# A two-layer graph network kernel on eight cores: another order of the first loads, and two idle matmuls moved

## The chip, the cores and the metric

The kernel runs on all 8 NeuronCores of one Trainium2 chip. Each core works on its own part of the batch and none talks to another. The metric is the device time of one execution in microseconds, and it is set by the slowest core.

## What is computed

32 graphs of 256 nodes with 256 features go through two layers, a graph attention layer (GAT) with one head and a masked multi-head attention layer with a gate. The change touches the beginning of the first layer:

```python
# x: (32, 256, 256) f32, adj: (32, 256, 256) int32, W: (256, 256), a: (512, 1)
h = jnp.maximum(_layernorm(x), 0.0)
Wh = jnp.matmul(h, W)
s_i = Wh @ a[:256, 0]
s_j = Wh @ a[256:, 0]
e = _leaky(s_i[:, :, None] + s_j[:, None, :])
e = jnp.where(adj > 0, e, -9e15)
attention = softmax(e, axis=1)
x = x + _leaky(einsum('bij,bjf->bif', attention, Wh))
...
h = jnp.maximum(_layernorm(x), 0.0)
q, k, v = h @ Wq.T, h @ Wk.T, h @ Wv.T            # 8 heads of 32
c = masked_softmax(q k^T / sqrt(32), adj) v
gate = sigmoid(concat([c, h]) @ Wg.T + bg)
x = x + gate * h + (1.0 - gate) * c
```

## The kernel before

Each core has four graphs (0 to 3) and all the weights. A graph's 256 nodes lie on the 128 partitions in two tiles. Every engine has its own program, written out by hand as a list of calls at the end of its block; semaphores join the programs. Nothing is scheduled by a planner: an engine works through its list in order, and an instruction that waits holds up all that stand behind it on that engine.

**SyncE** (from L808) issues all loads into one queue without waiting. Its list begins with x of graph 0, x of graph 1 (`load_graph`, L813), the attention vector a0 (`load_a0`, L819), the weight w0 (`load_w0`, L816), x of graph 2, the transposed adjacencies of graphs 0 and 1, and further weights. Each x, weight and adjacency of a graph is 256 KB; a0 is 2 KB.

**VectorE** (from L378) begins with `statistics(0, 0)` (mean and variance of graph 0, L452 and L456) and `normalise(0, 0)` (subtract the mean, cut at zero, L466, written to XN1), the same two for graph 1, and then `gat_vectors()` (L395). gat_vectors works out W a for both halves of a0 and writes the two results as two extra columns into the tile w0s, behind the 256 columns of w0. It needs w0 itself and the spread of a0 that TensorE leaves in a PSUM bank. Its end signals `wa_made`. Behind it stand the statistics of graph 2, the masks of graphs 0 and 1 and the column maxima of graph 0.

**TensorE** (from L132) first waits for the constants, then runs these calls, among others:

- `keep_warm(n, k)` (L157): n matmuls of an identity with 512 columns of it, into bank k. Their result is never read; I call them idle matmuls.
- `feature_transposes(g, k)` (L165): four transposes of XN1 of graph g. ScalarE copies the result to SBUF as HT (L616).
- `vector_rows(k)` (L172), the spread: one matmul with a single row of ones that copies the row a0 to all 128 partitions.
- `products(t, g, k)` (L185): tile t of graph g times w0, 256 columns for graph 0. The first waits for w0 and HT.
- `first_columns()` (L194): the two extra columns of graph 0's products, made apart since they need `wa_made`. ScalarE's product_out (L624) of graph 0 waits for them, and everything of graph 0 behind it.

A float32 matmul has two records in the trace, an idle matmul or a transpose one. The beginning of TensorE's list is

```python
pe.wait_ge(c_made, 7)
keep_warm(10, 0); feature_transposes(0, 0); vector_rows(1); products(0, 0, 2); feature_transposes(1, 3)
products(1, 0, 4); first_columns(); products(0, 1, 5); sibling_rows(0, 6); products(1, 1, 7)
```

Of the kernel before, what the change touches and what calls it, by code (L numbers as in the profile page):

```python
# [13 lines left out]
def gnn_kernel(nc: bass.Bass, x, adj, adjt, w0, a0, wq, wk, wv, wg, bg, out):  # L14
# [24 lines left out]
    with ctx:  # L39
# [93 lines left out]
        def _(pe):  # L133
            freed = {}

            def take(k, step, *signal):

                if k in freed:
                    pe.wait_ge(*freed[k])
                freed[k] = signal  # L140
                ring[step] = banks[k]
                return ring[step]
# [9 lines left out]
            def keep_warm(n, k):  # L152

                if k in freed:
                    pe.wait_ge(*freed[k])
                for _ in range(n):
                    pe.matmul(banks[k][:, :], identb[:, :], identb[:, :].rearrange("p (a c) -> p a c", a=1).broadcast_to([P, 4, P]),  # L157
                              start=True, stop=True)

            def feature_transposes(g, k):  # L160
                pe.wait_ge(ln_xn[0], g + 1)
                ps = take(k, ("h", g), h_out[g], 1)
                for f in range(FT):
                    for t in range(T):
                        last = pe.transpose(ps[:, f * N + t * P:f * N + (t + 1) * P], XN1[g % 2][:, t, f * P:(f + 1) * P], ident[:, :])  # L165
                last.then_inc(h_t, 1)

            def vector_rows(k):

                pe.wait_ge(a0_in, 16)  # L170
                ps = take(k, "a0", wa_made, 1)
                pe.matmul(ps[:, :], oner[0:1, :].bitcast(f32), a0r[:, :], start=True, stop=True).then_inc(a0_mm, 1)  # L172

            def products(t, g, k):

                if t == 0:
                    if g == 0:
                        pe.wait_ge(w0_in, 16)
                    if g == 1:
                        pe.wait_ge(wa_made, 1)  # L180
                    pe.wait_ge(h_out[g], 1)
                ps = take(k, ("wh", t, g), wh_out, T * g + t + 1)
                n = F + 2 if g else F
                for f in range(FT):
                    last = pe.matmul(ps[:, 0:n], HT[g % 2][:, f, t * P:(t + 1) * P], w0s[:, f, 0:n], start=(f == 0), stop=(f == FT - 1))  # L185
                if g:
                    last.then_inc(wh_mm, 1)

            def first_columns():

                pe.wait_ge(wa_made, 1)
                for t in range(T):
                    for f in range(FT):
                        last = pe.matmul(ring["wh", t, 0][:, F:F + 2], HT[0][:, f, t * P:(t + 1) * P], w0s[:, f, F:F + 2], start=(f == 0), stop=(f == FT - 1))  # L194
                    last.then_inc(wh_mm, 1)

            def sibling_rows(g, k):
                pe.wait_ge(wh_out, T * (g + 1))
                ps = take(k, ("sib", g), e0_leaky, T * (g + 1))
                for t in range(T):  # L200
                    last = pe.transpose(ps[:, t * P:(t + 1) * P], WH[g % 2][:, t, F:F + 1].broadcast_to([P, P]), ident[:, :])
                last.then_inc(sib_t, 1)
# [152 lines left out]
                last.then_inc(c_t, 1)  # L355

            pe.wait_ge(c_made, 7)
            keep_warm(10, 0); feature_transposes(0, 0); vector_rows(1); products(0, 0, 2); feature_transposes(1, 3)
            products(1, 0, 4); first_columns(); products(0, 1, 5); sibling_rows(0, 6); products(1, 1, 7)
            feature_transposes(2, 0); keep_warm(1, 1); sibling_rows(1, 1); products(0, 2, 3); keep_warm(1, 2)  # L360
            graph_sum(0, 2); products(1, 2, 4); feature_transposes(3, 6); keep_warm(1, 5); sibling_rows(2, 5)
# [446 lines left out]
        @block.sync  # L808
        def _(sp):
            def load_graph(g, *what):  # L810
                for name in what:
                    dst, src, signal = {"x": (X, x_v, x_in), "adjt": (ADJT, adjt_v, adjt_in), "adj": (ADJ, adj_v, adj_in)}[name]
                    sp.dma_start(dst[g][:, :, :], src[g]).then_inc(signal[g], 16)  # L813

            def load_w0():
                sp.dma_start(w0s[:, :, 0:F], cols(w0)).then_inc(w0_in, 16)  # L816

            def load_a0():
                sp.dma_start(a0r[:, :], a0.rearrange("n u -> u n")).then_inc(a0_in, 16)  # L819

            def load_weights(n):
                if n < 3:
                    sp.dma_start(raw[n][:, :, :], cols((wq, wk, wv)[n])).then_inc(w_in[n], 16)
                else:
                    to, half = ((raw[3], slice(FT, 2 * FT)), (wgc, slice(0, FT)))[n - 3]
                    sp.dma_start(to[:, :, :], cols(wg)[:, half, :]).then_inc(w_in[n], 16)

            def spread_mask(g):

                sp.wait_ge(m1_made[g], 1)  # L830
                if g >= 2:
                    sp.wait_ge(st_mm, FT * (g - 1))
                for c in range(HG):
                    for r in range(HG):
                        if r != c:
                            sp.dma_start(MR[g % 2][r * DK:(r + 1) * DK, c, :, :], M1[g][c * DK:(c + 1) * DK, :, :]).then_inc(mr_in[g], 16)

            def load_bias():
                sp.dma_start(bgs[:, :], bg).then_inc(bg_in, 16)

            def store(g, t=None):
                sp.wait_ge(fin[g], upto(0, t))
                sp.dma_start(out_v[g][:, tiles(t), :], OUT[g % 2][:, tiles(t), :]).then_inc(out_done[g % 2], 16)

            load_graph(0, "x"); load_graph(1, "x"); load_a0(); load_w0(); load_graph(2, "x"); load_graph(0, "adjt")
            load_graph(1, "adjt"); load_weights(0); load_graph(3, "x"); load_weights(1); load_graph(1, "adj")
            load_weights(3); load_graph(3, "adj"); load_weights(2); load_graph(2, "adjt"); load_graph(3, "adjt")
            load_weights(4); load_bias(); load_graph(0, "adj"); load_graph(2, "adj"); spread_mask(0); spread_mask(1)
            spread_mask(2); spread_mask(3); store(0); store(1); store(2); store(3, 1)
            for k, stores in enumerate((2, 1 + T)):  # L850
                sp.wait_ge(out_done[k], 16 * stores)
# [35 lines left out]
```

## Time and profile before

| what | us |
|---|---|
| median of 3 runs (lowest to highest) | 104.88 (104.42 to 104.96) |
| the profiled execution | 105.59 |
| its span, on core 4, the slowest | 103.8 |
| spans of the 8 cores | 101.9 to 103.8 |
| busy on core 4: TensorE, VectorE, ScalarE, GpSimd | 95.7, 75.8, 62.4, 27.4 |

The profile shows one execution. A core's span goes from its first to its last instruction, and the execution's time is a little longer than the longest span. The page shows the slowest core, but the trace holds all eight, and a view can be asked for any of them. TensorE is busy for 92% of the span, so what counts at the end of the program is mostly how soon TensorE's list gets going. Matmul ends are modelled: of two matmul groups in a row, the start of the next is a better mark than the end of the first.

### The profile page before, as it was taken

The numbers are of one execution on the slowest core, as the hardware profiler recorded it, in microseconds if no ns is written. First come the engines' busy times: TensorE is split into PE (matmuls) and PEld (weight loads), VectorE is DVE, ScalarE is ACT, GpSimd is POOL, SyncE is SP. The second block draws the span as 40 slices with busy tenths as digits, with TensorE's granted clock in tenths as the row PEclk, the third lists the DMA queues.
The fourth block names the chain that finished last, engine by engine and source line by source line (L and its number), as shares of the span: only waits on it lengthen the run. The fifth ranks groups of instructions, "written<-read, shape, count | busy, mean of one in ns | idle before, by whom it ended". The sixth has DMA issues, their size and how long they took to land.

```text
span 103.8 us, 2745 instructions; the slowest of 8 cores (101.9 to 103.8 us)
## 1 busy us (share of the span) xinstructions
PE 95.7 (92%) x992; PEld 71.9 (69%) x992; DVE 75.8 (73%) x288; ACT 62.4 (60%) x143; POOL 27.4 (26%) x38
## 2 busy tenths in 40 slices
PE   1987998999999999999999999999999999999950
PEld 0335984868897997775976887884569557985930
DVE  1667609999999994969963959999640942779881
ACT  4020589979699545586836874003649759955930
POOL 5000060510000597075300029600000009093040
PEclk9996799999999999999999999999999999999999
DMA  1968999800001112122112000022000000003223
GB/s 47 257 141 219 365 257 246 282 8 0 6 0 28 51 51 56 43 55 53 36 51 56 1 0 0 25 54 53 26 6 0 0 6 0 0 0 111 101 85 124
DMA packets 8464, 7.53 MB, mean 73 GB/s; under 512 B 1281, under 2 KB 8449, under 8 KB 8450
## 3 DMA queue, kind: packets, MB, share of 16 engines
q1 hardware_dynamic: 8306, 7.22, 24.8%
q8 instruction: 8, 0.13, 0.6%
q10 hardware_dynamic: 144, 0.13, 0.4%
q14 instruction: 6, 0.05, 0.2%
HBM read 4.72 MB, written 1.05 MB: 56 GB/s over the span
## 4 chain that ended last, share of the span: by engine, by line
PE 81%; DMA 6%; DVE 5%; ACT 2%; issue 2%; SPq 1%; DVEq 0%
PE bank L147 8%; PE bank L254 8%; PE bank L297 7%; PE bank L149 7%; PE bank L148 7%; PE bank L285 7%; PE bank L344 6%; DMA w0s<-in_w 6%; PE bank L185 6%; PE bank L210 5%; PE bank L280 3%; PE bank L310 3%; PE bank L277 3%; PE bank L354 2%; PE bank L219 2%
## 5 line engine op out<-in xcount | busy, mean ns | idle before, releaser
L500 DVE CUSTOM_DVE_ANT_0 SM<-bank,MN 128x256 f32<-128x256 f32 x64 | 22.9, 417 | 1.4 <-PE bank L254 1.4
L677 ACT ACTIVATE PT<-bank 128x512 f32<-128x512 f32 x32 | 17.0, 600 | 4.5 <-PE bank L285 3.2
L788 POOL TENSOR_TENSOR PA<-PT 128x256 f32<-128x256 f32 x12 | 9.1, 777 | 37.4 <-ACT PT L677 37.3
L518 DVE TENSOR_TENSOR PA<-PT 128x256 f32<-128x256 f32 x20 | 8.8, 471 | 4.9 <-ACT PT L677 4.9
L185 PE MATMUL bank<-w0s,HT 128*128 128x258 f32 (+1 forms) x32 | 9.6, 431 | 1.6 <-DMA w0s<-in_w 1.2
L254 PE MATMUL bank<-KT,QT 32*128 32x256 f32 x128 | 8.8, 393 | 0.2 <-issue 0.2
L185 PEld LDWEIGHTS bank<-w0s,HT 128*128 128x128 f32 x32 | 6.4, 217 | 3.4 <-DMA w0s<-in_w 2.1
L297 PE MATMUL bank<-PT,V 128*32 128x256 f32 x128 | 8.5, 384 | 0.0
L285 PE MATMUL bank<-QT,KT 32*128 32x256 f32 x128 | 8.3, 374 | 0.0
L210 PE MATMUL bank<-WH,E 128*128 128x256 f32 x32 | 7.8, 386 | 0.1
L452 DVE BATCH_NORM_STATS2 bst<-X 128x6 f32<-128x256 f32 x16 | 6.0, 417 | 2.2 <-POOL X L784 1.3
L344 PE MATMUL bank<-wgc,C 128*128 128x256 f32 x32 | 7.6, 379 | 0.0
L157 PE MATMUL bank<-identb 128*128 128x512 bf16 x15 | 5.6, 487 | 2.1 <-POOL identb L744 2.1
L254 PEld LDWEIGHTS bank<-KT,QT 32*128 32x128 f32 x128 | 6.0, 184 | 1.6 <-issue 0.6
L210 PEld LDWEIGHTS bank<-WH,E 128*128 128x128 f32 x32 | 5.7, 189 | 1.9 <-issue 1.2
L771 POOL TENSOR_SCALAR MN<-ADJ 128x512 bf16<-128x512 int32 x2 | 3.9, 1930 | 11.9 <-DMA ADJ<-in_adj 11.8
L285 PEld LDWEIGHTS bank<-QT,KT 32*128 32x128 f32 x128 | 6.2, 184 | 0.6
L616 ACT ACTIVATE HT<-bank 128x512 f32<-128x512 f32 x2 | 1.2, 598 | 8.9 <-PE bank L165 8.9
L344 PEld LDWEIGHTS bank<-wgc,C 128*128 128x128 f32 x32 | 5.8, 190 | 0.6
L297 PEld LDWEIGHTS bank<-PT,V 128*32 128x32 f32 x128 | 3.5, 109 | 3.4 <-issue 1.7
L779 POOL TENSOR_TENSOR WH<-WH,ri 128x512 f32<-128x512 f32 x2 | 2.1, 1043 | 13.9 <-DVE ri L483 13.9
L477 DVE CUSTOM_DVE_ANT_0 E<-E,M 128x256 f32<-128x256 f32 x8 | 3.1, 421 | 3.5 <-ACT E L631 3.4
(125 smaller groups left out, 248.5 us busy)
## 6 DMA issues: line engine op xcount, KB each, us to landing
MR<-M SPq DMA_DIRECT2D x48, 32.0 KB, 1.8
X<-in_x SPq DMA_DIRECT2D x4, 256.0 KB, 5.0
ADJT<-in_adjt SPq DMA_DIRECT2D x4, 256.0 KB, 7.7
ADJ<-in_adj SPq DMA_DIRECT2D x4, 256.0 KB, 8.0
out_dram<-OUT SPq DMA_DIRECT2D x3, 256.0 KB, 2.6
w0s<-in_w SPq DMA_DIRECT2D x1, 256.0 KB, 6.4
raw<-in_wq SPq DMA_DIRECT2D x1, 256.0 KB, 7.8
raw<-in_wk SPq DMA_DIRECT2D x1, 256.0 KB, 7.4
```

The lines of the kernel that those rows point to most:

```text
L147: pe.matmul(ps, lh, rh, start=start and n == 0, stop=False)
L148: pe.matmul(ps, lh, rl, start=False, stop=False)
L185: last = pe.matmul(ps[:, 0:n], HT[g % 2][:, f, t * P:(t + 1) * P], w0s[:, f, 0:n], start=(f == 0), stop=(f == FT - 1))
L210: last = pe.matmul(ps[:, t * F:(t + 1) * F], E0[g % 2][:, j, t * P:(t + 1) * P], WH[g % 2][:, j, 0:F], start=(j == 0), stop=(j == T - 1))
L254: last = pe.matmul(ps[r][:, t * N:(t + 1) * N], QT[g % 2][d, o, t * P:(t + 1) * P], KT[g % 2][d, o, :], start=True, stop=True)
L285: last = pe.matmul(ps[r][:, t * N:(t + 1) * N], KT[g % 2][d, o, t * P:(t + 1) * P], QT[g % 2][d, o, :], start=False, stop=(t == T - 1))
L297: last = pe.matmul(ps[r * DK:(r + 1) * DK, 0:N], V[g][:, t, o * P + r * DK:o * P + (r + 1) * DK], PT[HG * o + r][:, t, :], start=(t == 0), ...
L344: last = pe.matmul(ring["zt", g, t], C[g % 2][:, half, t * P:(t + 1) * P], wgc[:, half, :], start=False, stop=(half == FT - 1 and (t + 1) ...
L500: last = dve.tensor_tensor_reduce(out=SM[u][:, t, :], in0=ring["s", u, g][:, t * N:(t + 1) * N], in1=MN[g][:, t, :], scale=-1.0, scalar=BI ...
L518: dve.tensor_tensor(PA[u][:, :], PT[u][:, 0, :], PT[u][:, 1, :], ALU.add).then_inc(p_add[FT * g + u // HG], 1)
L677: act.activation(flat(PT[u][:, :, :]), ring["st", u, g][:, :], ACT.Exp, scale=SCALE).then_inc(p_exp, 1)
L788: pool.tensor_tensor(PA[u][:, :], PT[u][:, 0, :], PT[u][:, 1, :], ALU.add).then_inc(p_add[FT * g + u // HG], 1)
```

## The change

Two lists of calls are edited, one on TensorE and one on SyncE. No function is changed.

```diff
             pe.wait_ge(c_made, 7)
-            keep_warm(10, 0); feature_transposes(0, 0); vector_rows(1); products(0, 0, 2); feature_transposes(1, 3)
+            keep_warm(8, 0); feature_transposes(0, 0); vector_rows(1); keep_warm(2, 2); products(0, 0, 2); feature_transposes(1, 3)
...
-            load_graph(0, "x"); load_graph(1, "x"); load_a0(); load_w0(); load_graph(2, "x"); load_graph(0, "adjt")
+            load_graph(0, "x"); load_a0(); load_w0(); load_graph(1, "x"); load_graph(2, "x"); load_graph(0, "adjt")
```

On SyncE, at the start of its list, the rows differ as follows (X_0 to X_2 are x of graphs 0 to 2, ADJT_0 the transposed adjacency of graph 0):

```order
 L808 UNCONDITIONAL_BRANCH
 L813 DMA X_0<-in_x 128x2x256
-L813 DMA X_1<-in_x 128x2x256
 L819 DMA a0r<-in_a0 1x512
 L816 DMA w0s<-in_w0 128x2x256
+L813 DMA X_1<-in_x 128x2x256
 L813 DMA X_2<-in_x 128x2x256
 L813 DMA ADJT_0<-in_adjt 128x2x256
```

The load of x of graph 1 goes from the second place to the fourth, and a0 and w0 move up by one; x of graph 2 and all that follows keep their places.

On TensorE, from the start of its list to the transposes of graph 1 (XN1_0 and XN1_1 are the normalised features of graphs 0 and 1):

```order
 L132 UNCONDITIONAL_BRANCH
-L157 MATMUL bank0<-identb 128x512 x10
+L157 MATMUL bank0<-identb 128x512 x8
 L165 MATMUL bank0<-ident,XN1_0 128x128 x4
 L172 MATMUL bank1<-a0r,oner 128x512
+L157 MATMUL bank2<-identb 128x512 x2
 L185 MATMUL bank2<-w0s,HT_0 128x256 x2
 L165 MATMUL bank3<-ident,XN1_1 128x128 x4
```

Two of the ten idle matmuls go behind the spread of a0, into the bank that the first product will overwrite. VectorE, ScalarE and GpSimd keep their instructions and their order. On VectorE statistics and normalise of graph 1 stand ahead of gat_vectors in both kernels.

## Rows read from the trace of the kernel before

**Rows 1.** Spans of the cores, us from the first to the last instruction, and mean granted clock.
```profile
core 2: 101.9 us, clock 0.999
...
core 4: 103.8 us, clock 0.984
...
core 5: 102.7 us, clock 1.000
...
core 7: 103.0 us, clock 1.000
```

**Rows 2.** Chain of waits, core 4, first 14 us: start us, us, what.
```profile
2.14 6.36 DMA w0s<-in_w
...
8.54 2.07 PE bank L185 x4
```

**Rows 3.** Timeline of core 4: start us, us, engine line op out<-in xcount [idle before <-releaser].
```profile
2.15 3.67 PE L157 MATMUL bank<-identb 128*128 128x512 bf16 x10 [2.15 <-POOL identb L744]
...
5.66 0.60 PE L165 MATMUL bank<-ident,XN 128*128 128x128 f32 x4
...
6.19 1.12 PE L172 MATMUL bank<-a0r,oner 1*128 1x512 f32 x2
...
8.54 2.07 PE L185 MATMUL bank<-w0s,HT 128*128 128x256 f32 x4 [1.23 <-DMA w0s<-in_w]
...
12.36 0.95 PE L194 MATMUL bank<-w0s,HT 128*128 128x2 f32 x8
```

**Rows 4.** Stretches of core 4: busy us by engine, granted clock (PEclk), DMA.
```profile
8.00:9.00 1.00, 0.46 (x1) 0.46 (x2) 0.48 (x3) 0.00 (x0) 0.00 (x0) 0.66 0.98 219
...
10.00:11.00 1.00, 1.00 (x5) 0.80 (x4) 0.96 (x5) 0.00 (x0) 0.00 (x0) 0.50 1.00 332
```

**Rows 5.** Timeline of core 7, TensorE and VectorE.
```profile
2.14 4.45 PE L157 MATMUL bank<-identb 128*128 128x512 bf16 x10 [2.14 <-POOL identb L744]
...
5.40 0.75 DVE L452 BATCH_NORM_STATS2 bst<-X 128x6 f32<-128x256 f32 x2 [0.19 <-DMA X<-in_x]
...
6.38 1.06 PE L165 MATMUL bank<-ident,XN 128*128 128x128 f32 x4
...
7.37 1.46 PE L172 MATMUL bank<-a0r,oner 1*128 1x512 f32 x2
...
8.76 1.13 PE L185 MATMUL bank<-w0s,HT 128*128 128x256 f32 x4
...
9.73 0.60 PE L165 MATMUL bank<-ident,XN 128*128 128x128 f32 x4
...
11.04 0.95 PE L194 MATMUL bank<-w0s,HT 128*128 128x2 f32 x8
```

**Rows 6.** Timeline of core 5, SyncE, VectorE and TensorE.
```profile
2.22 0.39 SPq L816 DMA_DIRECT2D w0s<-in_w  x1
...
5.89 0.74 DVE L452 BATCH_NORM_STATS2 bst<-X 128x6 f32<-128x256 f32 x2
...
6.95 0.61 DVE L466 TENSOR_SCALAR XN<-X,mv 128x256 f32<-128x256 f32 x2
...
8.80 0.42 DVE L395 CUSTOM_DVE_ANT_0 C<-w0s,bank 128x256 f32<-128x256 f32 x1 [1.23 <-PE bank L172]
...
9.83 0.42 DVE L395 CUSTOM_DVE_ANT_0 C<-w0s,bank 128x256 f32<-128x256 f32 x1
...
10.84 0.95 PE L194 MATMUL bank<-w0s,HT 128*128 128x2 f32 x8
```

**Rows 7.** DMA issues of w0, core 0 and then core 5: KB, us from issue to landing.
```profile
w0s<-in_w SPq DMA_DIRECT2D x1, 256.0 KB, 4.1
...
w0s<-in_w SPq DMA_DIRECT2D x1, 256.0 KB, 5.8
```

**Rows 8.** Timeline of core 2, VectorE and TensorE.
```profile
5.47 0.61 DVE L466 TENSOR_SCALAR XN<-X,mv 128x256 f32<-128x256 f32 x2
...
6.29 0.60 PE L165 MATMUL bank<-ident,XN 128*128 128x128 f32 x4
```

## The prediction, made before the changed kernel was run

> **What bounds the kernel now.** I read the spans of the cores first, since the metric is the slowest of them [rows 1]. Core 4 is the slowest at 103.8 us and the only one of the four shown whose mean clock is well under 1; core 7 ends at 103.0, core 5 at 102.7, core 2 at 101.9. Then the start of the chain of waits on core 4 [rows 2]: it runs through the load of w0, issued at 2.14 and landed 6.36 us later, into the first products (L185). Then the timeline of the same core [rows 3]: ten idle matmuls, the transposes of graph 0 (L165), the spread of a0 (L172, over at 6.19 + 1.12 = 7.31), 1.23 us of nothing, products at 8.54, first_columns (L194) at 12.36. In the stretches of that core [rows 4] the granted clock is 0.66 on average from 8 to 9 us and 0.50 from 10 to 11: it fell from 2.4 to 1.2 GHz during or right behind that gap.
>
> Core 7 is the picture without the fall [rows 5]: the same sequence has no gap, the products start at 8.76 and first_columns at 11.04, 2.28 us later. On core 4 that piece took 12.36 - 8.54 = 3.82 us, so the fall cost 1.54 us there. By the end of the program core 4 is 0.8 us behind core 7 for a start of first_columns that is 1.32 us later, a ratio of 0.61; core 5 starts it 0.20 us before core 7 and ends 0.3 before [rows 1, 5, 6]. So I use the start of first_columns as the clock hand of a core: a microsecond there is worth 0.6 to 1 us at the end.
>
> The profiled execution took 105.59 us for a span of 103.8, so 1.79 lie around it. The median of the runs, 104.88, then means a span near 103.1, the one of core 7: the usual run is one in which no core loses its clock. 0.5% of this time, 0.52 us, is about what a measurement of this kernel tells from no change.
>
> **The change part by part.**
>
> *Two idle matmuls moved behind the spread.* Ten in 4.45 us [rows 5] are about 0.43 us each, 512 columns at 1.2 GHz. Eight end at 2.14 + 8 x 0.43 = 5.6 in place of 6.4. On core 7 the input of the transposes was ready by 5.4, when VectorE already asked for graph 1 [rows 5], so transposes and spread start 0.85 us earlier. But two idle matmuls then stand between the spread and the products. TensorE's work ahead of the first product is the same ten idle matmuls, four transposes and one spread, in another order, without a gap on core 7; on this core the products start where they did, at 8.8. Gain: 0. Where the input comes late, a gap opens: on core 2 it is ready at 5.47 + 0.61 = 6.08 [rows 8], 0.5 us behind the eighth idle matmul, and its transposes, today at 6.29, can start only 0.2 us earlier, against up to 0.43 us for the two idle matmuls put behind them at 2.4 GHz (half of 0.43 each, an estimate from the same row). That is a loss between 0 and 0.4, I take 0.2, on a core that ends 1.1 us before core 7 [rows 1]: it costs nothing.
>
> *w0 ahead of x of graph 1.* I count places among the loads of 256 KB, since a0 is 2 KB: w0 and x of graph 1 swap the second and the third. In the third place w0 landed after 4.1 us on core 0 and 5.8 on core 5 [rows 7], 6.4 on core 4 [rows 2], the other cores between these; with issues at 2.1 to 2.2 [rows 2, 6] that is 6.2 to 8.5 us. In the second place x of graph 1 landed at 5.4 on core 7 [rows 5]. So w0 should land near 5.4 and no product waits for it any more. On core 4 this is worth the gap of 1.23 and the fall behind it; on a core like core 7, where the spread ended last, it is worth 0.
>
> *x of graph 1 in the third place.* No trace shows it there. The bounds are its landing today, 5.4, and the latest of w0's, 8.5; the nearest rows are w0's, the same bytes in the same place of the same queue, so I take 6.2 to 8.5 by core. Behind it on VectorE stand, in program order, statistics and normalise of graph 1 and then gat_vectors, although that one needs only w0 and the spread. On core 5 the first two take from 5.89 to 6.95 + 0.61 = 7.56, 1.67 us; gat_vectors takes from 8.80 to 9.83 + 0.42 = 10.25, 1.45 us, and waits today for the spread [rows 6]. first_columns waits for gat_vectors. After the change it can't start before the landing of x + 0.05 + 1.67 + 1.45 + 0.1 for the two handovers, that is landing + 3.27. The other way, over the transposes of graph 1 and the second products, is landing + 1.72 + 0.1 + (11.04 - 9.73) [rows 5] = landing + 3.13, a little shorter. Today both have slack: 5.4 + 3.27 = 8.7 on core 7 against 11.04. With x in the third place the slack is gone as soon as it lands after 11.04 - 3.27 = 7.8. Of today's eight landings in this place two are later, 8.0 (core 5) and 8.5 (core 4): they give starts of 11.27 and 11.77.
>
> *Everything else* stays: the loads behind keep their places, so the statistics of graph 2 wait for the same landing; if VectorE leaves gat_vectors up to 1 us later, it is graph 2's transposes that are late next.
>
> **The sum.** Against the profiled execution: core 4 goes from 12.36 to 11.77, 0.59 x 0.61 = 0.36 earlier, to 103.4; core 5 goes from 10.84 to 11.27, to 103.1; core 7 stays at 103.0. The slowest is 103.4 + 1.79 = 105.2, which is 0.4 below 105.59 and 0.3 above the median. Against the median, whose slowest start is 11.04: the latest x among eight cores gives 11.27 to 11.77, 0.23 to 0.73 later, times 0.6 to 1, so 0.14 to 0.73 us. I take 0.4, between the two: **105.3 us**. The gap that closes was absent from the usual run; the one that opens, for x of graph 1, is there in every run in which one core of eight gets it late.
>
> **The rivals.**
>
> *Faster: the closed gap is what counts.* If most runs have a core that waits for w0 like core 4 did, though with a smaller fall, and x lands by 7.8 everywhere, the slowest start drops to that of cores without a wait. The slowest span then drops from 103.1 to something between core 5's 102.7 and core 2's 101.9 [rows 1], nearer the first, since cores like 5 and 7 have nothing to gain: 0.6 us, 104.3 us. The three runs lie 0.6 us or more under the profiled one, so at most a smaller fall is in them. Against it speak the eight landings, which show the third place late as often as w0 was.
>
> *Slower: the clock rises later.* On core 7 all ten idle matmuls and the transposes (1.06 us, against 0.60 on core 4) ran at 1.2 GHz, and the clock rose within the spread [rows 3, 5]. With only eight ahead, the transposes and the one-row spread make up more of what TensorE does before the rise. If that doesn't hold the rise where it was, the rest of the spread, the two idle matmuls and the products run at half speed: 1.54 us as on core 4, and up to 1 us more ahead of it, times 0.6 to 1: 106.4 us. It decides if any core reaches its first product at 1.2 GHz. Core 7 speaks against it: its clock rose a microsecond after the last idle matmul, with nothing but transposes and the spread in between. The Trainium skill speaks for it: "TensorE: Matmul & The Clock Gate", Part 4: PE-mode transpose, has it that a transpose does not count as TensorE being busy in the way a matmul does; by that rule the four transposes would not help the rise, and this rival would be the outcome on cores like core 7.
>
> *Slower: the clock falls in the new gap.* With w0 early, core 4 starts its products at 7.3 to 7.7 and is through by 8.6, then waits for the transposes' input until 8.5 + 1.8 = 10.3. That is 1.7 us of idle TensorE against the 1.23 after which the clock fell. The fall would meet the second products and what follows, 1.54 x 0.6 to 1, so 105.8 to 106.4: 106.1 us. It decides where x lands later than about 8.2.
>
> *No effect.* x lands by 7.8 on all cores, or loads in one queue don't land in the order of issue and x is as early as today: 104.9.
>
> **How the numbers follow.** Forecast (x late, no clock event on the slowest core) 0.52, its own range 104.9 to 105.8, of which 0.30 lies within 0.5% of the median (up to 105.4) and 0.22 above. No effect 0.14. Faster 0.10. Later rise 0.10. Fall in the new gap 0.14. Slower by over 0.5%: 0.22 + 0.10 + 0.14 = 0.46; within: 0.30 + 0.14 = 0.44; faster: 0.10. The range 104.4 to 106.5 leaves out the larger part of the faster case and the top of the two clock cases, under 0.2 together.
>
> **What would show it.** Right: w0 lands before 6 and nothing waits for it; x of graph 1 lands between 6 and 8.5; statistics (L452) of graph 1 wait for a DMA on most cores; on the slowest core gat_vectors (L395) starts right behind normalise (L466) in place of behind the spread; first products on cores with no wait for w0 where they are today. Wrong: x before 6, first_columns on the slowest core under 10.9, or matmuls of 1.2 GHz at the first product on several cores. A median under 104.4 would mean that the wait for w0 was part of the usual run.

## The result, and the profile after

| | before | after |
|---|---|---|
| median of the runs beside each other, us | 104.75 (104.42 to 106.38, 6 runs) | 107.48 (106.22 to 107.89, 6 runs) |
| ratio after / before | | 1.024, 95% interval 1.018 to 1.030 |
| profiled execution, us | 105.59, span 103.8 (core 4) | 107.47, span 105.6 (core 5) |
| first_columns start on the slowest core, us | 12.36 | 13.62 |

The changed kernel is 2.7 us slower. The ratio leaves out the executions in which one die's cores ran slow, so it is not the quotient of the two medians. The forecast, 105.3 with a range up to 106.5, was wrong.

The spans of the cores after, us, with the mean granted clock, answer to [rows 1]:

```profile
core 2: 105.4 us, clock 1.000
core 3: 103.6 us, clock 0.992
...
core 5: 105.6 us, clock 1.000
...
core 7: 102.7 us, clock 0.994
```

Cores 2 and 5 stand out by 1.8 us or more; the six others lie between 102.3 and 103.6, within the bounds of the eight before [rows 1]. In five of the six executions of the changed kernel at least one core has a span of 105.4 or more, and not always the same one; in the sixth, of 106.22 us, the longest span is 104.4. So the question is what cores 2 and 5 did differently. The chain of waits of core 5, first 15 us (start us, us, what), answers to [rows 2]:

```profile
2.14 3.60 PE bank L157 x8
5.74 0.85 PE bank L165 x4
6.59 2.00 PE bank L172 x2
8.59 0.97 PE bank L157 x2
9.56 1.71 PE bank L185 x4
11.27 0.85 PE bank L165 x4
12.12 1.71 PE bank L185 x4
13.82 1.17 PE bank L194 x8
```

Before, this chain contained a load. Now it holds nothing but TensorE's own list, piece behind piece: from 2.14 us on core 5 waits for no transfer and for no other engine. What is wrong is how long the pieces take. The timeline of the same core (start us, us, engine, line) beside that of core 7 shows it. Core 5, which answers to [rows 3]:

```profile
5.53 1.06 PE L165 MATMUL bank<-ident,XN 128*128 128x128 f32 x4
...
6.52 2.07 PE L172 MATMUL bank<-a0r,oner 1*128 1x512 f32 x2
...
8.53 1.03 PE L157 MATMUL bank<-identb 128*128 128x512 bf16 x2
...
9.35 1.91 PE L185 MATMUL bank<-w0s,HT 128*128 128x256 f32 x4
...
13.62 1.37 PE L194 MATMUL bank<-w0s,HT 128*128 128x2 f32 x8
```

Core 7, which answers to [rows 5]:

```profile
6.13 0.66 PE L165 MATMUL bank<-ident,XN 128*128 128x128 f32 x4 [0.40 <-DVE XN L466]
...
6.72 1.12 PE L172 MATMUL bank<-a0r,oner 1*128 1x512 f32 x2
...
7.78 0.60 PE L157 MATMUL bank<-identb 128*128 128x512 bf16 x2
...
8.22 1.03 PE L185 MATMUL bank<-w0s,HT 128*128 128x256 f32 x4
...
11.08 1.05 PE L194 MATMUL bank<-w0s,HT 128*128 128x2 f32 x8
```

The same instructions take 1.6 to 1.9 times as long on core 5: transposes 1.06 against 0.66, the spread 2.07 against 1.12, two idle matmuls 1.03 against 0.60, products 1.91 against 1.03. The eight idle matmuls at the head, 512 columns each, take 3.60 us on core 5 and 3.59 on core 7. On core 5 the transposes start at 5.53, so each takes (5.53 - 2.14) / 8 = 0.42, which is 1.2 GHz. Core 7 went to 2.4 GHz behind them; core 5 stayed at 1.2 through the first products, the second transposes and the second products, and rose only around first_columns. That start is 13.62 against 11.08, 2.54 us later, and the span is 2.9 us longer. Core 2 repeats it to the hundredth, spread 2.07 and first_columns 13.62; on core 6 the rise came in the middle of the spread (1.47).

A warning on reading this: a stretch of core 5 (busy us by engine, then granted clock, DMA) answers to [rows 4], and its clock column does not show the slow start.

```profile
9.00:10.00 1.00, 1.00 (x4) 0.82 (x3) 0.96 (x5) 0.00 (x0) 0.00 (x0) 1.00 1.07 300
```

It says 1.00 where products take 1.91 us; it had said 0.50 for the fall on core 4 [rows 4]. For a start that has never been fast, the clock has to be read from the durations of equal matmuls.

The load that the forecast worried about is seen best on core 3, where x of graph 1 came last:

```profile
8.23 0.75 DVE L452 BATCH_NORM_STATS2 bst<-X 128x6 f32<-128x256 f32 x2 [2.78 <-DMA X<-in_x]
...
9.83 0.41 DVE L395 CUSTOM_DVE_ANT_0 C<-w0s,bank 128x256 f32<-128x256 f32 x1
9.97 0.66 PE L165 MATMUL bank<-ident,XN 128*128 128x128 f32 x4 [0.90 <-DVE XN L466]
...
11.34 1.05 PE L194 MATMUL bank<-w0s,HT 128*128 128x2 f32 x8
```

VectorE waits 2.78 us for the load, gat_vectors (L395) follows behind normalise, and first_columns starts at 11.34. This core ends at 103.6, the last of the six cores with a fast clock and 2.0 us ahead of core 5.

### The profile page after: what moved, and what is told of

The parts are those of the page before. It is cut to its first block, busy times and chain, and to the rows that moved or that the text cites. A ratio compares the mean times of both kernels' runs of the same rounds, so it can differ in the third digit from the quotient of the medians.

```text
span 105.6 us, 2745 instructions; the slowest of 8 cores (102.3 to 105.6 us)
## 1 busy us (share of the span) xinstructions
PE 98.6 (93%) x992; PEld 73.5 (70%) x992; DVE 75.8 (72%) x288; ACT 62.4 (59%) x143; POOL 27.4 (26%) x38
## 4 chain that ended last, share of the span: by engine, by line
PE 87%; DVE 5%; ACT 2%; issue 2%; POOL 1%; DVEq 0%; POOLq 0%
PE bank L147 8%; PE bank L254 8%; PE bank L297 7%; PE bank L149 7%; PE bank L148 7%; PE bank L285 7%; PE bank L344 6%; PE bank L185 6%; PE bank L210 5%; PE bank L157 5%; PE bank L280 3%; PE bank L310 3%; PE bank L277 3%; PE bank L165 2%; PE bank L172 2%
## 5 line engine op out<-in xcount | busy, mean ns | idle before, releaser
L185 PE MATMUL bank<-w0s,HT 128*128 128x258 f32 (+1 forms) x32 | 10.1, 450 | 0.4 <-DVE HT L444 0.4
L157 PE MATMUL bank<-identb 128*128 128x512 bf16 x15 | 6.5, 545 | 2.1 <-POOL identb L744 2.1
L477 DVE CUSTOM_DVE_ANT_0 E<-E,M 128x256 f32<-128x256 f32 x8 | 3.1, 422 | 3.9 <-ACT E L631 3.9
```

## The experiments

My theory after this profile: with two full matmuls fewer ahead of the transposes and the one-row spread (L172 reads one partition of a0), TensorE's clock has not risen by the first product on one or two cores of eight, and the slowest core sets the time. Two rivals: the loads cause it (x of graph 1 late), and the two idle matmuls cost their time where they now stand, whatever the clock does.

### The two halves of the change, each alone

e1_loads_only takes the new order of loads and leaves TensorE as before:

```diff
-            load_graph(0, "x"); load_graph(1, "x"); load_a0(); load_w0(); load_graph(2, "x"); load_graph(0, "adjt")
+            load_graph(0, "x"); load_a0(); load_w0(); load_graph(1, "x"); load_graph(2, "x"); load_graph(0, "adjt")
```

> The new order of loads, with all ten idle matmuls ahead as before. Clock theory (the loss comes from the two idle matmuls that left their place: on some cores TensorE is still at 1.2 GHz at the first products): the loss is nearly gone, 104.9 to 105.3 us, and products of about 1.9 us (L185 of graph 0) are seen on no core or one. Load theory (the loss comes from x of graph 1 in the third place): the whole loss stays, 107 us or more. In both, statistics of graph 1 start at 7.2 to 8.2 us.

Measured: 105.02 us against 104.86, ratio 1.001 (0.998 to 1.004). No core has slow products; the spread takes 1.12 to 1.46. Statistics of graph 1 start between 6.69 and 7.65, earlier than expected, first_columns between 9.80 and 11.04. The new order of loads alone does not cost the 2.7 us.

e2_idle_only takes the other half:

```diff
-            keep_warm(10, 0); feature_transposes(0, 0); vector_rows(1); products(0, 0, 2); feature_transposes(1, 3)
+            keep_warm(8, 0); feature_transposes(0, 0); vector_rows(1); keep_warm(2, 2); products(0, 0, 2); feature_transposes(1, 3)
```

> The old order of loads, with eight idle matmuls ahead and two behind the spread. Clock theory: the loss is all there, 107.0 to 107.6 us, with one to three cores whose spread takes about 2.07 us, whose first products take 1.9 and whose first_columns start at 13 to 14 us. Load theory: 104.6 to 105.0, as before the change.

Measured: 107.38 us against 104.86, ratio 1.025 (1.022 to 1.029): the whole loss. In the profiled execution one core alone, core 0, shows the slow start, in its timeline:

```profile
5.77 1.11 PE L165 MATMUL bank<-ident,XN 128*128 128x128 f32 x4
...
6.82 2.07 PE L172 MATMUL bank<-a0r,oner 1*128 1x512 f32 x2
...
9.65 1.91 PE L185 MATMUL bank<-w0s,HT 128*128 128x256 f32 x4
...
13.91 1.08 PE L194 MATMUL bank<-w0s,HT 128*128 128x2 f32 x8
```

Its span is 105.6; the seven other cores start first_columns at 10.15 to 10.43 and span 102.0 to 102.3. In each of the three other executions, too, at least one core has a span of 105.5 or more. One core of eight is enough. The seven have the two matmuls in the same place, so it is not the time of these two that costs. The rival of the loads falls with e1 and e2.

### The order or the kind of work ahead of the rise

Both of the next runs start from the changed kernel, new loads included. e4_two_before_spread puts the two idle matmuls one place earlier, ahead of the spread:

```diff
-            keep_warm(8, 0); feature_transposes(0, 0); vector_rows(1); keep_warm(2, 2); products(0, 0, 2); feature_transposes(1, 3)
+            keep_warm(8, 0); feature_transposes(0, 0); keep_warm(2, 2); vector_rows(1); products(0, 0, 2); feature_transposes(1, 3)
```

> The changed kernel with the two idle matmuls between the transposes and the spread in place of behind the spread. If what counts is how much full-row work stands ahead of the one-row spread, most of the loss goes: 105.0 to 106.0 us, with at most one core at first_columns after 12 us in the profile. If the idle matmuls must stand in one piece at the head, or the transposes spoil it, it stays near 107. Load theory: no difference to the changed kernel, 107.4.

Measured: 105.21 us, ratio to the kernel before 1.004 (1.002 to 1.007). No core is slow at the products. Core 6 is one whose transposes ran as on core 5 of the changed kernel (from 5.53, in 1.06):

```profile
6.38 1.06 PE L157 MATMUL bank<-identb 128*128 128x512 bf16 x2
...
7.38 1.27 PE L172 MATMUL bank<-a0r,oner 1*128 1x512 f32 x2
...
8.57 1.13 PE L185 MATMUL bank<-w0s,HT 128*128 128x256 f32 x4
```

The idle matmuls at 6.38 still run at 1.2 GHz, the spread behind them is the piece in which the clock rises, and the products are fast. The same two matmuls one place later, and the clock stays down.

e3_full_spread leaves the changed order as it is and makes the spread a matmul over all 128 partitions: a0 lies in the first row of a tile of zeros, so the product is the same. a0's load now waits for the zeros.

```diff
-        w0s, a0r = sb("w0s", [P, FT, F + 2], f32), sb("a0r", [1, 2 * F], f32)
+        w0s, a0r = sb("w0s", [P, FT, F + 2], f32), sb("a0r", [P, 2 * F], f32)
...
-                pe.matmul(ps[:, :], oner[0:1, :].bitcast(f32), a0r[:, :], start=True, stop=True).then_inc(a0_mm, 1)
+                pe.matmul(ps[:, :], oner[:, :].bitcast(f32), a0r[:, :], start=True, stop=True).then_inc(a0_mm, 1)
...
+            dve.memset(a0r[:, :], 0.0).then_inc(a0_zero, 1)
...
-                sp.dma_start(a0r[:, :], a0.rearrange("n u -> u n")).then_inc(a0_in, 16)
+                sp.wait_ge(a0_zero, 1)
+                sp.dma_start(a0r[0:1, :], a0.rearrange("n u -> u n")).then_inc(a0_in, 16)
```

> The changed kernel, but the spread of a0 multiplies all 128 rows: the other 127 rows of a0r are zeroed early on VectorE, so the result is the same and the matmul takes the same columns. If the clock did not rise because the spread uses a single row, it now rises by its end on every core: 104.8 to 105.3 us, no spread of over 1.9 us. If the transposes are what does not bring the clock up, or if the number of idle matmuls alone decides, it stays at 107 or more, with one to three cores at first_columns after 13 us. Load theory: 107 or more too, but with first_columns late through L395 and not through products of 1.9 us.

Measured: 104.97 us, ratio 1.002 (1.000 to 1.004). No core is slow at the products. Core 3 is the one with the longest spread:

```profile
5.53 1.06 PE L165 MATMUL bank<-ident,XN 128*128 128x128 f32 x4
...
6.38 1.65 PE L172 MATMUL bank<-a0r,oner 128*128 128x512 f32 x2
...
8.30 1.03 PE L185 MATMUL bank<-w0s,HT 128*128 128x256 f32 x4
```

The transposes are as slow and as early as on core 5 of the changed kernel (5.53, 1.06), and here the clock rises within the spread. Order and number of matmuls and the order of loads are those of the changed kernel; the rows that the spread reads are the difference, beside the zeroing, for which a0 is issued 0.2 us later. The 2.5 us are gone. This tells the theory from the rival that only the place of the two matmuls counts.

### What brings the clock up, by itself

Two kernels, each run once, are the kernel before with other work in place of its ten idle matmuls. In e6_one_row_idle each of the ten reads one row of the identity instead of 128:

```diff
+            def one_row_idle(n, k):
+                for _ in range(n):
+                    pe.matmul(banks[k][:, :], identb[0:1, :], identb[0:1, :].rearrange("p (a c) -> p a c", a=1).broadcast_to([1, 4, P]),
+                              start=True, stop=True)
...
-            keep_warm(10, 0); feature_transposes(0, 0); vector_rows(1); products(0, 0, 2); feature_transposes(1, 3)
+            one_row_idle(10, 0); feature_transposes(0, 0); vector_rows(1); products(0, 0, 2); feature_transposes(1, 3)
```

> The kernel before, but the ten idle matmuls use one row of the identity in place of 128; columns and count are the same. If one-row matmuls don't bring the clock up, all eight cores reach their first products at 1.2 GHz: spread about 2.07 us, products about 1.9, first_columns at 13 to 14.5, and 107 to 108 us. If a busy TensorE is enough whatever its rows, the records look as in the kernel before: 104.4 to 105.0 us.

Measured: 109.99 us in one run. All eight cores are slow at the first products; core 1 (lines five further down than before):

```profile
2.14 4.44 PE L162 MATMUL bank<-identb 1*128 1x512 bf16 x10 [2.14 <-POOL identb L749]
...
7.56 2.07 PE L177 MATMUL bank<-a0r,oner 1*128 1x512 f32 x2
...
9.56 2.08 PE L190 MATMUL bank<-w0s,HT 128*128 128x256 f32 x4
...
12.28 1.16 PE L190 MATMUL bank<-w0s,HT 128*128 128x256 f32 x4
...
13.28 0.95 PE L199 MATMUL bank<-w0s,HT 128*128 128x2 f32 x8
```

The ten take the time that the full ones took (4.44 us, against 4.45 in [rows 5]), but the clock is not up before the second products, near 12.3. The time is 2 us more than expected: on cores 0, 2 and 3 the clock rose later still, near 18 (first_columns took 1.71 us there, and products that start at 15.55 took 2.07), and the spans are 107.7 to 108.1 against 104.8 to 105.7 on the five others.

In e7_transpose_idle 17 transposes of the identity, in fp32 like the kernel's own, stand there:

```diff
+            def transpose_idle(n, k):
+                for _ in range(n):
+                    pe.transpose(banks[k][:, 0:P], ident[:, :], ident[:, :])
...
-            keep_warm(10, 0); feature_transposes(0, 0); vector_rows(1); products(0, 0, 2); feature_transposes(1, 3)
+            transpose_idle(17, 0); feature_transposes(0, 0); vector_rows(1); products(0, 0, 2); feature_transposes(1, 3)
```

> The kernel before, but 17 transposes of the identity (0.25 us each at 1.2 GHz, 4.25 us in all) stand in place of the ten idle matmuls. If transposes don't bring the clock up, as the Trainium skill has it (TensorE: Matmul & The Clock Gate, Part 4: PE-mode transpose), all eight cores reach their first products at 1.2 GHz: 107 to 108 us. If they count like matmuls, no core or one does: 104.4 to 105.2. If they count in part, some cores do: 107 or more with several cores between.

Measured: 108.52 us in one run, with the cores divided. Core 0 and then core 4:

```profile
6.81 2.07 PE L176 MATMUL bank<-a0r,oner 1*128 1x512 f32 x2
...
8.81 2.07 PE L189 MATMUL bank<-w0s,HT 128*128 128x256 f32 x4
...
5.82 0.81 PE L169 MATMUL bank<-ident,XN 128*128 128x128 f32 x4
...
6.56 1.12 PE L176 MATMUL bank<-a0r,oner 1*128 1x512 f32 x2
...
7.61 1.13 PE L189 MATMUL bank<-w0s,HT 128*128 128x256 f32 x4
```

Cores 0, 2 and 7 are slow (spans 106.6 to 106.7), five cores are fast (101.7 to 102.3), and on core 4 the clock rose within the transposes of graph 0, with nothing but transposes on TensorE until then. The 17 take 3.89 us, half a microsecond less than ten idle matmuls, so that some cores miss the rise is no sign against transposes: eight full matmuls lost two cores in the changed kernel and one in e2. By the time alone this run would have looked like a verdict against transposes; the table of cores turns it round. That transposes are as good as matmuls of the same duration is not shown by one run.

### Kernels built on the finding

e5_eight_full_rows: the loads of before, the full-row spread of e3, and eight idle matmuls with none behind the spread.

```diff
-            keep_warm(10, 0); feature_transposes(0, 0); vector_rows(1); products(0, 0, 2); feature_transposes(1, 3)
+            keep_warm(8, 0); feature_transposes(0, 0); vector_rows(1); products(0, 0, 2); feature_transposes(1, 3)
```

> The kernel before with eight idle matmuls ahead in place of ten, none behind, and the spread over all 128 rows. If the one-row spread was what made ten idle matmuls necessary, the clock is up by the first products on every core with two fewer: first_columns of the slowest core at 10.4 to 10.8 us against 11.0, and 104.3 to 104.7 us. If the number of idle matmuls alone decides, this has two fewer than any kernel so far and is the worst: 107 or more.

Measured: 104.26 us against 104.77, ratio 0.995 (0.993 to 0.997): **faster than the kernel before by 0.5%**, and so faster than the changed one. Spans are 100.4 to 102.5, first_columns starts between 8.94 and 10.22. The latest of these is core 3:

```profile
6.46 1.75 PE L172 MATMUL bank<-a0r,oner 128*128 128x512 f32 x2
...
8.04 1.03 PE L185 MATMUL bank<-w0s,HT 128*128 128x256 f32 x4
...
10.22 0.95 PE L194 MATMUL bank<-w0s,HT 128*128 128x2 f32 x8
```

With the full-row spread the two idle matmuls can go. Eight idle matmuls with the one-row spread and nothing behind it were not run, so that the full rows take their place is argued from e2 and e3.

e8_reordered asks whether the new order of loads can pay. With a0 and w0 early, gat_vectors, both products of graph 0 and first_columns need nothing of graph 1, so they go ahead of it; the spread is the full-row one.

```diff
-            keep_warm(10, 0); feature_transposes(0, 0); vector_rows(1); products(0, 0, 2); feature_transposes(1, 3)
-            products(1, 0, 4); first_columns(); products(0, 1, 5); sibling_rows(0, 6); products(1, 1, 7)
+            keep_warm(4, 0); vector_rows(1); feature_transposes(0, 0); keep_warm(3, 2); products(0, 0, 2); products(1, 0, 4)
+            first_columns(); feature_transposes(1, 3); products(0, 1, 5); sibling_rows(0, 6); products(1, 1, 7)
...
-            selections(); statistics(0, 0); normalise(0, 0); statistics(0, 1); normalise(0, 1); gat_vectors()
+            selections(); statistics(0, 0); normalise(0, 0); gat_vectors(); statistics(0, 1); normalise(0, 1)
...
-            features_out(0); features_out(1); inverse_std(0, 0); inverse_std(0, 1); product_out(0, 0)
-            product_out(1, 0); inverse_std(0, 2); gat_leaky(0); product_out(0, 1); product_out(1, 1); column_exps(0)
+            features_out(0); inverse_std(0, 0); product_out(0, 0); product_out(1, 0)
+            features_out(1); inverse_std(0, 1); gat_leaky(0); inverse_std(0, 2); product_out(0, 1); product_out(1, 1); column_exps(0)
```

> An attempt to use w0's early landing. Loads in the new order; the full-row spread goes ahead of the transposes behind four idle matmuls, three more fill the copy of HT; gat_vectors goes ahead of the statistics of graph 1 on VectorE; both products of graph 0 and first_columns go ahead of the transposes of graph 1, and ScalarE copies graph 0's products ahead of graph 1's features. No term waits for x of graph 1 before first_columns. If the wait for x through gat_vectors is what used up the gain of w0's place, first_columns starts at 9.5 to 10.3 us on all cores and the time is 103.6 to 104.4. If a0 lands later than 4 us or the clock rises late behind so few idle matmuls, it is 105 or more.

Measured: 105.05 us, ratio 1.003 (1.001 to 1.005): a miss. first_columns did come early, 8.56 to 9.67, but the column maxima of graph 0 (L477) start at 13.62 to 14.28 all the same. On core 4:

```profile
7.27 0.75 DVE L452 BATCH_NORM_STATS2 bst<-X 128x6 f32<-128x256 f32 x2
...
9.37 0.95 PE L194 MATMUL bank<-w0s,HT 128*128 128x2 f32 x8
...
10.18 0.63 PE L165 MATMUL bank<-ident,XN 128*128 128x128 f32 x4
...
11.59 1.11 PE L185 MATMUL bank<-w0s,HT 128*128 128x258 f32 x4 [0.78 <-ACT HT L617]
...
12.54 0.38 PE L201 MATMUL bank<-ident,WH 128*128 128x128 f32 x2
...
13.94 0.42 DVE L477 CUSTOM_DVE_ANT_0 E<-E,M 128x256 f32<-128x256 f32 x1 [2.87 <-ACT E L632]
```

sibling_rows of graph 0 (L201), which the maxima need, stands in TensorE's list behind the transposes and the first products of graph 1. The late load is not what holds these up: on all eight cores the statistics of graph 1 follow gat_vectors on VectorE with no wait, and on seven the transposes of graph 1 follow first_columns with none. The products wait, 0.78 us on core 4, for ScalarE's copy of those transposes (L617). So the place of sibling_rows is the cause that the next run tests, but the wait for x of graph 1, which its expectation names, is not in this trace. Core 6, the slowest here with a span of 103.5, idled 0.31 us ahead of the transposes and 0.78 ahead of the products of graph 1, and its granted clock fell to 0.50 from 12 to 15 us.

e9_reordered_siblings moves sibling_rows ahead of the products, with two idle matmuls to cover:

```diff
-            first_columns(); feature_transposes(1, 3); products(0, 1, 5); sibling_rows(0, 6); products(1, 1, 7)
+            first_columns(); feature_transposes(1, 3); keep_warm(2, 5); sibling_rows(0, 6); products(0, 1, 5); products(1, 1, 7)
```

> As the reordered kernel, but sibling_rows of graph 0 goes ahead of graph 1's products, behind two idle matmuls. In the reordered kernel first_columns started at 8.6 to 9.7 us and nothing came of it, since sibling_rows stood behind products of graph 1, which waited for x of graph 1. If that was where its gain went, the column maxima of graph 0 (L477) start at 11.5 to 12.5 us in place of 13.6 to 14.3, and the time is 103.8 to 104.6. If graph 1 sets the end anyway, it stays at 105.0.

Measured: 104.52 us against 104.67, ratio 0.998 (0.995 to 1.001). Core 4 again:

```profile
11.20 0.38 PE L201 MATMUL bank<-ident,WH 128*128 128x128 f32 x2
...
12.85 0.43 DVE L477 CUSTOM_DVE_ANT_0 E<-E,M 128x256 f32<-128x256 f32 x1 [0.15 <-ACT E L632]
```

The maxima come a microsecond earlier, 12.10 to 13.32 over the cores, though later than expected on most. The time lies in the range expected, but it is not clear of no change. The new order of loads, even with the lists fitted to it, gives no more than e5 gave without it.

## Why the prediction was wrong, point by point

**The step that failed** is the first of the sum: "TensorE's work ahead of the first product is the same ten idle matmuls, four transposes and one spread, in another order [...] Gain: 0". It counted TensorE's time and took the pieces for interchangeable. They are not: a one-row spread ahead of the two full matmuls left the clock down on two cores, the full-row spread in the same place (e3) or the matmuls ahead of it (e4) did not, and with one-row matmuls in the place of the idle ones it was up on no core by the products (e6). The term put at 0 cost 2.5 us by itself (e2), nearly all of the 2.7.

**The rival that came true** was "the clock rises later", with its condition as stated, a first product at 1.2 GHz on any core. It had a chance of 0.10. What kept the chance low was core 7 of the kernel before, whose clock rose with only transposes and the spread since the last idle matmul [rows 5]. That row shows when the clock rose, not what had earned it; ten matmuls stood ahead of it. One core was also poor evidence where the slowest of eight decides: in e2 seven cores rose in time, and the time was lost all the same.

**Its size.** The rival was put at 1.54 us and up to 1 us more, together 2.54, times 0.6 to 1, and 106.4 took the low end of that. On core 5 first_columns starts 2.54 us behind core 7. That this is exactly the upper end is luck, as core 7 had its own wait for x: core 5 is 3.05 behind core 6 (10.57) and 2.28 behind core 3 (11.34). The factor at the end of the program was 2.9 / 2.54 = 1.14 rather than 0.6. The 0.6 came from one pair of cores 1.32 us apart [rows 1, 3, 5] and did not carry over; the other pair of the same paragraph, cores 5 and 7, gives 0.3 / 0.20 = 1.5, above the range that was drawn from them. With 2.54 times 1 the rival would have read 104.9 + 2.54 = 107.4; measured 107.48.

**Its reason.** The rival named the transposes and the one-row spread, and gave a reason for the transposes alone. Five cores of e7 reached 2.4 GHz on transposes alone. The Trainium skill, "TensorE: Matmul & The Clock Gate", Part 4: PE-mode transpose, has a transpose not count as a busy TensorE in the way a matmul does; e7 does not agree for these fp32 transposes, and the measurement decides. It was the one-row spread that did not help. The same page's Part 1 has the warm-up as a budget of time and not of a number of matmuls, whatever is issued in it; e6, slow on all eight cores after 4.44 us of one-row matmuls without a gap, does not agree with that either.

**x of graph 1 in the third place**: right in mechanism. The statistics of graph 1 wait for the load on all eight cores, and gat_vectors starts behind normalise. The bound "landing + 3.27" for first_columns gives 8.23 - 0.05 + 3.27 = 11.45 on core 3, measured 11.34; on core 7 it gives 11.19, measured 11.08, so as a bound it was 0.11 too high. The statistics after start at 7.25 to 8.23, inside the forecast's 6.2 to 8.5. The price of +0.4 us is not shown. By the ratios e1 is at +0.12 and e3 at +0.20, both with intervals that include nothing, and e4 at +0.43, which is clear of it; but e3 and e4 change TensorE's list too, and in e1 x came by 7.65, before the 7.8 from which the forecast counted a cost. In the changed kernel core 3 would have been the slowest without cores 2 and 5, which gives 103.6 + 1.87 = 105.4 as an estimate, with the 1.87 between span and time of that execution.

**w0 in the second place**: nothing waits for it, as forecast. It was issued at 1.62 to 1.72 and took 4.0 to 5.1 us by core, so it landed at 5.6 to 6.7, later than the 5.4 forecast (only core 0 has it before 6, the sign named for right), without a cost. The gap that it closes on a core like 4 bought nothing that e1 could show.

**The clock falls in the new gap**: not seen on the core where it was likeliest. On core 3 TensorE idled 0.90 us ahead of the transposes of graph 1, and these took 0.66, which is fast. The 1.7 us gap which that rival asked for did not arise. In e8, another list, the clock of one core did fall, behind gaps of 0.31 and 0.78 us.

**What stays open**: which core misses the rise. It was 2 and 5 in the changed kernel, 0 in e2, and 0, 2 and 7 in e7. Cores 2 and 5 of the changed kernel ran the transposes at 1.2 GHz from 5.53 on, right behind the idle matmuls, but so did cores 3 and 6, of which 3 had the spread in 1.12 and 6 rose within it; no run here settles it. Nor is it shown what ends a slow start. On cores 0, 2 and 7 of e7 nothing but the spread used a single row, and it was over at 8.81; yet the clock stayed down through products, transposes and first_columns, and products at 14.80 still took 2.07 us. So the runs show that the one-row spread can make a core miss the rise; when the clock then comes up they do not explain.

## What to carry to other kernels

When idle matmuls at the start of a program are moved or thinned, list what is left ahead of the point where the clock must be up, by kind and not only by time: here a one-row matmul filled time without bringing the clock up, and filled with zero rows to 128 it took its part in it. Judge such a change by the slowest of all cores, from a table of equal matmuls by core, since one core in eight that missed the rise was enough for the whole loss (e2). Bringing a load forward did not pay here: what it displaced, x of graph 1, was then waited for on every core, and with the lists rewritten to use w0 early (e8, e9) no gain was clear.

## What the runs showed of the hardware that was not expected

- Ten one-row matmuls of 512 columns took 4.44 us without a gap and left all eight cores at 1.2 GHz at the first products (e6). With ten full ones the spread took 1.12 to 1.46 on every core in before and in e1, so the clock was up by its end.
- A slow start costs long: where the clock had not risen by the spread's end, it stayed down on core 5 through products, transposes and products until about 13.6, though TensorE had not idled since 2.14. In e6 it rose near 12.3 at the earliest, and near 18 on three cores; the three slow cores of e7 had it near 18 as well.
- The granted clock of the profile reads 1.00 during such a start (core 5 after, from 4 to 11 us), and 0.50 during a fall (core 4 before, from 9 to 11).
- The spread over 128 rows is not dearer than over one: two matmuls of it took 1.02 us at 2.4 GHz (e3), against 1.12 for one row.
